# One line of steps for the first three passes of a two-layer decoder kernel

### What is the reference?

```python
x = _layernorm(x + _L0_attn_ref(x, ...))             # pass A: self attention, 256 keys, no output projection
x = _layernorm(x + _L0_xattn_ref(x, ctx, ctx, ...))  # pass B: cross attention, 77 keys
x = _layernorm(x + _L0_ffn_ref(x, ...))              # pass B: MLP with quantized weights and activations
x = _layernorm(x + _L1_attn_ref(x, ...))             # pass C: self attention with rotary positions
x = _layernorm(x + _L1_xattn_ref(ctx, x))            # pass C: pairwise distances; then the alignment; pass D: expand
x = _layernorm(x + _L1_ffn_ref(x, ...))              # pass D: self attention with normed queries and gates
```

### What does the change do?

`run` is gone for the first three passes. `front_line` makes one line of steps for A, B and C, walked in one block. `seam` interleaves the steps that are left of one pass (`after`) with the first ones of the next (`before`): each step gets an estimated time, and they are sorted by it. The tiles of stream s of the three passes share one area of SBUF, so a stream's first load of the next pass waits for that stream's own last layer norm alone. The weights of B, and the bias rows of B and C, are loaded at the start of the line, those of C during B into the tiles of A's weights and B's key weights. The three biases are split by GpSimd in the setup block. The weights of D are loaded at the start of the alignment block. `xqT` becomes a view of `xT`. Everything else in the long diff is the renaming of tiles (`x0[s]` to `T.x0[s]`) and of the engines' functions.

```diff
+SEAMS = {"B": (60.0, 0.6, 6.0), "C": (100.0, 0.7, 6.0)}
+def seam(after, before, spread, step_time, delay):
+    at, free, last = [], {}, 0.0
+    for n, step in enumerate(after):
+        at.append((spread * n / len(after), n, step))
+        free[step[2]] = spread * n / len(after)
+    for n, step in enumerate(before):
+        if step[0] == "load":
+            at.append((free[step[2]] + step_time, len(after) + n, step))
+            free[step[2]] += delay
+        else:
+            free[step[2]] = last = max(free[step[2]] + step_time, last)
+            at.append((free[step[2]], len(after) + n, step))
+    return [step for _, _, step in sorted(at)]
+
+def front_line(nb):
+    line = []
+    late = None
+    for phase in "ABC":
+        before, body, after = orders(phase)
+        turns = nb // STREAMS[phase] - 1
+        if late is None:
+            line += before + [("weights", "B", 0)]
+        else:
+            line += seam(late, before, *SEAMS[phase])
+        if phase == "B":
+            line += [("weights", "C", 0)]
+        line += body * turns
+        if phase == "B":
+            line += [("weights", "C", 1)]
+        late = after
+    return line + late
...
# setup block, GpSimd
+                pool.wait_ge(consts_loaded, 16 * len(loads))
+                for n, out3 in split.items():
+                    high, low, rest = (split_part[i][:] for i in range(3))
+                    link_split(pool.tensor_copy(high, bias_row[n][:]))
+                    link_split(pool.tensor_tensor(rest, bias_row[n][:], high, ALU.subtract))
+                    link_split(pool.tensor_scalar(out3[:], high, ident[:, 0:1], None, ALU.mult))
+                    for i in (1, 2):
+                        link_split(pool.tensor_copy(low, rest))
+                        link_split(pool.tensor_tensor(rest, rest, low, ALU.subtract))
+                        link_split(pool.tensor_scalar(low, low, ident[:, i:i + 1], None, ALU.mult))
+                        link_split(pool.tensor_tensor(out3[:], out3[:], low, ALU.add))
...
# first loads of a batch in B
+                            if ck.turn == 0:
+                                ck.wait("x_ready", ("ln", "A1", s))
+                            elif ck.turn == 1:
+                                sp.wait_ge(tokens_stored["A"][s], 16 * (nb // STREAMS["A"]))
...
# VectorE, first v of each stream of each pass
+                        if ck.turn == 0:
+                            dve.memset(T.vv[s][:, :, :, HD:HD + 1], 1.0)
+                            dve.memset(T.vv[s][:, :, :, HD + 1:VW], 0.0)
...
-        run("A")
-        run("B")
-        run("C")
+        with ExitStack() as front:
+            x, mp, pr = shared("A", front)
...
+            tiles = {phase: [] for phase in "ABC"}
+            for s in range(STREAMS["A"]):
+                for phase in "ABC":
+                    with ExitStack() as area:
+                        tiles[phase].append(Tiles(phase, s, area, x[s], mp[s]))
+                sb(f"area{s}", [P, AREA // 4], F32, front)
+            line = front_line(nb)
...
# alignment block, ahead of the loads of the distances
+                for n, t in last.w.items():
+                    sp.dma_start(t[:].rearrange("p a b -> p (a b)"), io[n]).then_inc(weights_loaded["D"], 16)
+                for n, t in last.row.items():
+                    sp.dma_start(t[:], io[n][None, :].partition_broadcast(P).rearrange("p o d -> p (o d)")).then_inc(
+                        weights_loaded["D"], 16)
```

More of the change, by code:

```diff
@@ L216, in orders, with pass_of @@
     after = [step for step in body if step not in ahead and step[0] != "load"]
-    return before, body, after, ahead
+    return before, body, after
+def pass_of(step):
+    kind, what = step[:2]
+    if kind in ("load", "fetch", "weights"):
+        return what
+    if kind == "store":
+        return {"A1": "A", "F": "B", "A3": "C", "D": "C", "A4": "D"}[what]
+    return {"A1": "A", "A2": "B", "F": "B", "B": "B", "A3": "C", "C": "C", "A4": "D", "E": "D"}[what]
+def seam(after, before, spread, step_time, delay):
[28 more added lines that the diff above has]
+    return line + late
 def bank_uses(step):
@@ L235, in signals @@
     kind, att = step[0], step[1]
-    if kind in ("load", "store", "fetch"):
+    if kind in ("load", "store", "fetch", "weights"):
         return []
@@ L382, in build @@
         ones = sb("ones", [P, S])
+        split = {n: sb(n + "_split", [P, D], BF16) for n in SPLIT_BIASES}
         power = sb("power", [P, QT * H])
@@ L394, in build @@
             spx = sb("spx", [P, 4, H], F32, setup)
+            bias_row = {n: sb(n + "_row", [P, D], F32, setup) for n in SPLIT_BIASES}
+            split_part = [sb(f"split{i}", [P, D], BF16 if i < 2 else F32, setup) for i in range(3)]
             block = setup.enter_context(nc.Block())
@@ L404, in build @@
                       (rope_sin[:].rearrange("p t d -> p (t d)"), io["rope_sin"])]
+            loads += [(t[:], io[n][None, :].partition_broadcast(P).rearrange("p o d -> p (o d)"))
+                      for n, t in bias_row.items()]
             @block.sync
@@ L466, in _, with __init__, one @@
                                        ALU.mult))
+        class Weights:
+            def __init__(self, att, of, where):
+                self.w = {f"{att}_w{n}": sb(f"{att}_w{n}", [P, FC, D], F32, where) for n in of}
+                self.row = {n: sb(n, [P, D], F32, where) for n in ALL_BIASES if n.startswith(att) and n not in SPLIT_BIASES}
         class Tiles:
[L472 to L480, removed]
+            def __init__(self, phase, s, where, x, mp):
+                def one(name, shape, dt=F32):
+                    return sb(f"{phase}{name}_{s}", shape, dt, where)
@@ L482, in __init__ @@
                 att = PASSES[phase][0]
[L483 to L486, removed]
@@ L495, in __init__ @@
[L495 to L499, removed]
+                self.x, self.mp = x, mp
+                self.x0 = one("x0", [P, QT, D])
+                self.ke = [one(f"k{e}", [P, FC, keys]) for e in range(2)]
@@ new lines, in __init__ @@
+                self.qe2 = one("q", [P, 2, FC, S])
+                self.qe = [self.qe2[:, e] for e in range(2)]
+                self.kb = one("kb", [P, FC, keys], BF16)
+                self.qb = [one(f"qb{e}", [P, FC, S], BF16) for e in range(2)]
+                self.vv = one("v", [P, nt, H, VW])
+                self.rc = one("rc", [P, QT, H])
+                self.stats, self.mv = one("stats", [P, QT, 6]), one("mv", [P, QT, 2])
+                self.ve, self.rstd = one("ve", [P, QT, 2]), one("rstd", [P, QT, 2])
@@ L500, in __init__ @@
+                self.xT = self.x0T = self.atT = self.ctxT = self.xq = self.xqT = self.hq = self.qsc = None
+                self.th = self.hid = self.xq_f = self.hqT = self.qk = self.qr = self.csq = self.xsq = None
+                self.dist = self.r2 = self.r3 = self.path = self.ctx = self.ends = self.sq = self.nrm = None
+                self.lg = self.ex = self.top = self.gs = None
                 if phase == "A":
-                    self.x0T, self.outT, self.at = each("x0T", [P, FC, S]), each("outT", [P, H // 4, S]), each("at", [P, QT, D])
+                    self.x0T, self.outT, self.at = one("x0T", [P, FC, S]), one("outT", [P, H // 4, S]), one("at", [P, QT, D])
@@ L509, in __init__ @@
-                    self.hq, self.hid = each("hq", [P, HID], BF16), each("hid", [P, 2, HALF])
-                    self.qsc = each("qsc", [P, QT, 16])
-                    self.th = views(self.qe2, "p i t d -> p i (t d)")
+                    self.outT, self.at, self.atT = one("outT", [P, H // 4, S]), one("at", [P, QT, D]), one("atT", [P, FC, S])
+                    self.ctxT = one("ctxT", [P, FC, C])
+                    self.xq = one("xq", [P, QT, D], BF16)
+                    self.xqT = self.xT[:].rearrange("p f n -> p (f n)").bitcast(BF16)[:, 0:FC * S].rearrange(
+                        "p (f n) -> p f n", f=FC)
@@ L513, in __init__ @@
+                    self.hq, self.hid = one("hq", [P, HID], BF16), one("hid", [P, 2, HALF])
+                    self.qsc = one("qsc", [P, QT, 16])
+                    self.th = self.qe2[:].rearrange("p i t d -> p i (t d)")
                     self.xq_f = self.at
-                    self.hqT = [t[:].rearrange("p g n -> p (g n)").bitcast(BF16).rearrange(
-                        "p (t j n) -> p t j n", t=QT, j=HC) for t in self.outT]
+                    self.hqT = self.outT[:].rearrange("p g n -> p (g n)").bitcast(BF16).rearrange(
+                        "p (t j n) -> p t j n", t=QT, j=HC)
@@ L516, in __init__ @@
                 if phase in "CD":
-                    self.qk, self.qr = each("qk", [P, 2, QT, D]), each("qr", [P, 2, QT, D])
-                    self.outT = views(self.qk, "p i t d -> p (i t) d")
-                    self.at, self.atT = part(self.qr, 0), part(self.qr, 1)
+                    self.qk, self.qr = one("qk", [P, 2, QT, D]), one("qr", [P, 2, QT, D])
```

(160 more changed lines are left out.)

349 lines of the change are left out of this document (158 added, 191 removed).

### Where does the old version spend its time?

How to read it: one execution, slowest core, us unless ns; L and a number is a source line. 1 busy time by engine, 2 the same in 40 slices (tenths; PEclk the granted TensorE clock), 3 DMA queues, 4 the chain that set the end, 5 groups by cost and what they waited for, 6 DMA issues and landing times. The chain is left out here.

```text
span 6938.8 us, 142816 instructions
## 1 busy us (share of the span) xinstructions
PE 5833.5 (84%) x54914; PEld 3891.8 (56%) x54914; DVE 5421.7 (78%) x12498; ACT 3827.0 (55%) x7089; POOL 2562.4 (37%) x2572
## 2 busy tenths in 40 slices
PE   6999999688888888886999999999239889898987
PEld 4666666355554545454666666666126666666665
DVE  6888888588888888886777777777668878787786
ACT  5777777345454545453556556556325555555554
POOL 0121121122222222222444543534126566566655
PEclk9999999788888888888999999999669999999999
DMA  1111111100000000000000100100100000000000
GB/s 57 44 41 50 41 43 42 31 20 24 20 24 20 24 20 24 20 18 28 29 28 22 33 28 22 33 26 23 38 19 25 28 18 26 18 28 22 23 28 12
DMA packets 140391, 194.38 MB, mean 28 GB/s; under 512 B 25809, under 2 KB 63697, under 8 KB 139345
## 3 DMA queue, kind: packets, MB, share of 16 engines
q1 hardware_dynamic: 139728, 185.26, 8.6%
HBM read 113.03 MB, written 72.18 MB: 27 GB/s over the span
## 5 line engine op out<-in xcount | busy, mean ns | idle before, releaser
L1085 DVE TENSOR_REDUCE Dmp<-pj 128x2 f32<-128x512 f32 x1024 | 647.2, 684 | 145.0 <-PE pj L800 143.1
L1085 DVE TENSOR_REDUCE Amp<-pj 128x2 f32<-128x512 f32 x1024 | 644.2, 682 | 118.4 <-PE pj L800 118.3
L1085 DVE TENSOR_REDUCE Cmp<-pj 128x2 f32<-128x512 f32 x1024 | 643.3, 684 | 89.9 <-PE pj L800 89.3
L938 ACT ACTIVATE Dpr<-st 128x512 f32<-128x512 f32 x1024 | 528.9, 604 | 276.0 <-PE st L735 275.0
L938 ACT ACTIVATE Apr<-st 128x512 f32<-128x512 f32 x1024 | 528.7, 602 | 274.1 <-PE st L735 272.4
L938 ACT ACTIVATE Cpr<-st 128x512 f32<-128x512 f32 x1024 | 529.5, 606 | 250.6 <-PE st L735 249.2
L1020 POOL TENSOR_SCALAR Bve<-Bmv 128x2 f32<-128x2 f32 x128 | 29.4, 229 | 1345.8 <-DVE Bmv L1152 1345.8
L996 POOL TENSOR_TENSOR Dnrm<-Dnrm,power 128x32 f32<-128x32 f32 x64 | 348.6, 5447 | 162.4 <-DVE Dnrm L1063 162.4
L1020 POOL TENSOR_SCALAR Ave<-Amv 128x2 f32<-128x2 f32 x64 | 14.7, 230 | 1018.7 <-DVE Amv L1152 1018.7
L938 ACT ACTIVATE Bpr<-st 77x512 f32<-77x512 f32 x512 | 262.0, 593 | 191.7 <-PE st L735 191.1
L735 PE MATMUL st<-Dq,Dk 32*128 32x256 f32 x4096 | 346.6, 418 | 22.4 <-DVE Dq L1092 11.8
(11 more groups left out here) (310 smaller groups left out, 16000.7 us busy)
## 6 DMA issues: line engine op xcount, KB each, us to landing
Ax0T<-in_xT SPq DMA_DIRECT2D x64, 256.0 KB, 2.9
Ax<-in_x SPq DMA_DIRECT2D x64, 256.0 KB, 3.3
x_A_scratch<-Ax SPq DMA_DIRECT2D x64, 256.0 KB, 2.0
Bx<-x_A_scratch SPq DMA_DIRECT2D x64, 256.0 KB, 2.9
x_B_scratch<-Bx SPq DMA_DIRECT2D x64, 256.0 KB, 2.0
Cx<-x_B_scratch SPq DMA_DIRECT2D x64, 256.0 KB, 2.9
x_C_scratch<-Cx SPq DMA_DIRECT2D x64, 256.0 KB, 2.1
Dx<-x_C_scratch SPq DMA_DIRECT2D x64, 256.0 KB
```

The source lines that it names most:

```text
L938: ck.tell(act.activation(dst, st[bank][0:n, :], ACT.Exp, scale=HD ** -0.5), "probs_ready", step)
L1085: ins = dve.tensor_reduce(dst, src, AX.X, ALU.max, negate=True)
```

### How long did it take before?

| | |
|---|---|
| median of 3 runs | 6939.03 us |
| profiled execution | 6940.81 us, span 6938.8 us |
| busy over the span | PE 84%, PEld 56%, DVE 78%, ACT 55%, POOL 37% |
| setup block | ends near 34 us; first matmul of pass A at 42.05 us |
| pass A to B | last store of A issued 1258.61, first weights of B 1261.11, last operation of the bias split 1276.09, first matmul of B 1283.93 us |
| pass B to C | last layer norm of B ends 3190.7, first weights of C 3193.14 us |
| alignment to D | alignment stored 5101.29, first weights of D 5103.47, first loads of D's batches 5116.40 us |

### What was expected?

The passes were taken as bound by TensorE or VectorE throughput, with time lost emptying and refilling between them. Sum: 6939 - 55 - 22 + 13 - 8 = 6867 us, range 6828 to 6910 us.

### What happened to the run time?

The kernel needs nearly the same time, 0.35% less.

| | before | after |
|---|---|---|
| median | 6939.03 us (7 runs) | 6915.93 us (7 runs, 6905.56 to 6921.32) |
| ratio to before | | 0.9965, 95% interval 0.9954 to 0.9976 |
| profiled execution | 6940.81 us, span 6938.8 us | 6921.32 us, span 6919.5 us |

The kernel is faster by 0.35%, 23 us, where 72 us were forecast. The profiled execution after is the slowest of the seven, so the two traces differ by 19.3 us and not by 23. The page of the profile after: the span, the busy shares, and the slices of TensorE and VectorE.

What follows compares the result with a forecast made beforehand.

Steps and rivals of the forecast that it cites:

- What bounds the kernel in the passes: Mid-pass throughput: TensorE busy 95% in the first pass, VectorE 87% in the second, TensorE 92% in the third.
- 81 us are lost at the first seam: Between first and second pass: VectorE's 83.5 us of work would fill 99 us at 0.84, so 81 us are lost.
- The 34 us at the second seam: Between second and third pass: VectorE's work at 0.87 would fill 126 of 160 us, so 34 us are lost.
- the new line interleaves the last steps of one pass with the first of the next: At both seams: steps of adjoining passes are mixed, in an order fixed in advance.
- two thirds of the lost time come back: At the two seams: 55 us regained at the first and 22 us at the second.
- The second seam's 22 us: Between second and third pass: two thirds of the 34 us lost there come back, 22 us.
- The fear that the fixed order makes every engine wait for one late chain: Rival at the seams: only 15 us regained together, splits cost 30 us, ending at 6946 us; no separate chance given.
- The start: Setup block: 33 linked GpSimd split operations end near 51 us instead of 34; net 13 us lost.
- the row of 1.24 us: Setup block: nearest measured time for a 128x256 operation, from which about 1.1 us per GpSimd split operation was taken.
- The last pass: Its loads start at 5116.40 us behind weights and a split; about 12 us of that go.
- 5.5 us lost between the last store of the third pass and the last load of the distances: Before the last pass: seven more transfers ahead of the distance loads give back some 4 us.

### Why was the prediction wrong?

The change was forecast to save 72 us, 77 of them at the two seams, and saved 23 us. The main cause: the new line does not overlap the computing of the passes. At the first seam every computing step of the second pass stands behind the last step of the first, because the second pass begins with stream 3 and stream 3 leaves the first pass last; at the second seam the same holds for stream 0. With the interleaving taken out altogether the kernel took 6913.3 us, as long as with it (6915.9 us; ratios to the kernel before 0.9967 and 0.9965); only three loads go out earlier with it, worth 3.7 us in the traces. What the change gained is, for the rest, the empty time between two blocks, in which weights were loaded, tiles cleared and biases split: TensorE's first matmul of the second pass followed the last store of the first by 25.3 us before and by 4.1 us after.

Point by point:

- What bounds the kernel in the passes, and that 81 us are lost at the first seam, are readings that no run speaks against; by the same reckoning 55 of the 81 us are still lost after the change. The 34 us at the second seam were reckoned by another rule: with the second pass's VectorE share of 0.87 alone, though VectorE is busy only 0.74 in the third pass. With 0.80, between the two as at the first seam, 24 us are lost, and two thirds of them are 16 us.
- That the new line interleaves the last steps of one pass with the first of the next: this is the step that failed. It was taken from what the code sets out to do. The list that the function returns was not followed for one stream; it shows that only loads are interleaved.
- That two thirds of the lost time come back, 55 us at the first seam and 22 at the second: 22.8 and 7.4 us came. More was within reach at the first seam: with the second pass's streams numbered the other way round, so that it begins with the stream that is free first, the seam gave 46.7 us (first store of the first pass to last load of the second: 2915.6 us before, 2868.9 us then), and the kernel with this and a plain second seam took 6891.1 us, ratio 0.9934 (0.9921 to 0.9948).
- The second seam's 22 us were not reached with overlap either, in the placements that were tried. Its removed gap was 11.3 us (last store to first matmul 14.5 us before, 3.2 us after), and 3.1 us came back between that matmul and the first store (86.3 and 89.4 us), a stretch in which the value tiles are now cleared too; whether that is the cause was not tried. With the streams paired and 24 steps of the third pass put ahead of the second pass's last store, the seam got slower by 10.7 us than after the change; with five of them there it got 3.0 us faster, 10.4 us in all.
- The fear that the fixed order makes every engine wait for one late chain was the right mechanism for the wrong kernel: the change as written is safe from it only because it does not interleave. When 24 steps were interleaved at the second seam, TensorE stood 15.8 us for one load and later 10.3 us for one rotation.
- The start, forecast at 13 us lost, cost 9.7 us. The splits on GpSimd set the end of the setup block, as forecast, but ended at 46.9 us, not 51 us; the row of 1.24 us was too dear for them, most took 0.40 to 0.94 us.
- The last pass: 12.9 us gained between the last load of the distances and the first load of the last pass (forecast 12), 5.5 us lost between the last store of the third pass and the last load of the distances (forecast 4).

With the measured terms in the place of the forecast ones the sum is 6939 - 22.8 - 7.4 + 9.7 + 5.5 - 12.9 = 6911 us, 5 us from the median.

### What carries over to other kernels?

Before a gain from interleaving two schedules is forecast, follow the merged list for the last stream of the old stage and the first stream of the new one: if they are the same stream and the new stage keeps its own order, no computing overlaps. Pair the stage's first stream with the one that is free first; here that took a new numbering of the streams and a few steps held back. In a fixed order that each engine works through from front to back, an early step with a late operand stops all work behind it (TensorE stood 15.8 us here), so place a step where its load has landed and leave it late when in doubt.

### What did the hardware show that was not expected?

In the setup block of the changed kernel GpSimd's split operations took 0.92 us (a 128x256 TENSOR_SCALAR) while VectorE reduced the weights (14.51 to 21.44 us), and 2.65 us while VectorE went over 128x2048 weight tiles with TENSOR_SCALAR; behind these they took 0.94 and 0.92 us again. GpSimd's shorter forms grew too, from 0.40 to 1.27 us and from 0.67 to 1.53 us. Timeline of the kernel after, GpSimd and below it VectorE:

```profile
17.99 0.92 POOL L490 TENSOR_SCALAR split<-split,ident 128x256 bf16<-128x256 bf16 x1
...
30.50 2.65 POOL L490 TENSOR_SCALAR split<-split,ident 128x256 bf16<-128x256 bf16 x1
...
36.94 0.94 POOL L490 TENSOR_SCALAR split<-split,ident 128x256 bf16<-128x256 bf16 x1
```

```profile
14.51 6.93 DVE L523 TENSOR_REDUCE setup_small<-wf 128x1 f32<-128x2048 f32 x3 [11.87 <-DMA A_bk_row<-in_A_bk]
...
29.91 1.57 DVE L534 TENSOR_SCALAR wu<-wt 128x2048 bf16<-128x2048 f32 x1
```

VectorE paid as well: its nine passes over the weight tiles took from 22.87 to 35.84 us, 13.0 us, beside GpSimd, and from 22.73 to 34.22 us, 11.5 us, in the kernel with the splits on VectorE. The Trainium skill, SBUF — State Buffer, § Who interferes with whom, states that VectorE's TENSOR_SCALAR in a mode with two ports and GpSimd contend for one pair of ports, which is held for a whole instruction, while its TENSOR_REDUCE stays out of it on this chip. The traces agree: beside the passes a GpSimd operation of this form was longer by 1.7 us, beside the reductions it was not longer.

The last pass, whose steps are the same before and after and in all the experiments, took 1711.5 to 1714.4 us from its first output store to its last in four of the eight traces, at a mean granted clock of TensorE of 0.96, and 1719.3 to 1726.8 us in the other four, at 0.94. What decides between the two is not shown.
